# A vision-tower kernel: M formed first on GpSimd in two parts that TensorE adds, other pieces moved in the queues, five PSUM banks for the first expert tiles

## The chip, the cores and the metric

The kernel runs on all 8 NeuronCores of one Trainium2 chip as one program. Each core has a matrix engine (TensorE, PE in the profile), a vector engine (VectorE, DVE), an activation engine (ScalarE, ACT), GpSimd (POOL) and SyncE (SP), which issues the loads and stores here. Each engine works through its own queue in the order in which the program wrote it, and waits at semaphores. The metric is the device time of one execution in microseconds, that of the slowest core.

## The reference

For each of four images `x` (64 channels, 64 x 64 pixels), in float32:

```python
# 1. tokenizer: per-pixel 3x3 filter weights, applied to every channel
y = relu(bn(einsum('oc,bchw->bohw', conv1_w, x)))            # 64 -> 16
wdyn = einsum('ok,bkhw->bohw', conv2_w, y) + conv2_b          # 16 -> 9 taps
out = einsum('bckhw,bkhw->bchw', unfold3x3(x), wdyn)          # reshape: 4096 tokens of 64
# 2. class token in front; layer norm; two diagonal complex state space models,
#    one forward and one backward in the sequence; y = gelu(C x_state + D u); residual
# 3. layer norm; hidden = gelu(u @ W1 + b1) (64 -> 256); logits = hidden @ Wg + bg (8 experts)
#    the best expert's hidden @ Wd[e] + bd[e], weighted by its softmax; residual
```

Two cores share one image: each computes the tokens of its half of the sequence, and what it needs of the other half's state (the odd core works on a mirrored image).

## The kernel before

**Front.** Four quarters of the image are reduced by `conv1` on TensorE (`reduce`), ScalarE applies the ReLU, and `weigh(n)` makes the filter weights of three taps each; VectorE adds their bias (`add_bias`). The tokens come in four chunks, nine taps each. Per tap, VectorE multiplies weights and pixels (`multiply(n, k)`, line 367, one operand in PSUM) and TensorE transposes and accumulates the product (`add_up(n, k)`, line 450, four matmuls on the identity or a shifted identity). After a chunk ScalarE computes the moments of its tokens (`moments`, lines 593 and 598), GpSimd the inverse root (`norm`, line 724 the power), VectorE scales (`scale`, line 378), TensorE transposes back (`turn_out`, line 465) and ScalarE copies the result, `u` (`keep_u`). For the last chunk VectorE makes the statistics itself (lines 401 and 405).

Between the taps TensorE has the matrices of the state space model to build. GpSimd forms M (the input side, lines 778 to 782: two products and their difference) and N (the output side, line 797). TensorE turns M into `LV` (`enter_matrices`, line 485), into the carry (`carry_matrices`, line 511) and, with W1, into what `hidden_matrices` needs; `enter_other` (line 532) and `enter_own_first` (line 540) apply `LV` to u for the other half and the own half of the sequence. `token_matrices` (line 499) makes KI out of M0 and N.

`keep_warm` issues matmuls on a constant whose result nobody reads.

**Scan.** `enter_back`, `enter_forward` and `within` (lines 1007, 997, 1015) bring u into the states' basis, VectorE rotates, scans and turns back (`states`), `leave(d, i)` (line 1026) brings the states to the tokens, ScalarE applies the GELU, `turn_in(i)` (line 1051) transposes.

**Tiles.** Items 0 and 1 are the two halves of the core's tokens, in reversed order of place, eight tiles of 128 tokens each; item 2 is the class token with its pair. The tiles go through the banks in `TILE_ORDER`. `speak(i, t)` (line 1164) multiplies the hidden values of a tile with all experts' Wd into one PSUM bank (six matmuls: high and low parts); VectorE weighs the experts by the gate (`multiply(i, t)`, line 1511) and folds (`fold`, line 1522); GpSimd adds up the rest. Between item 0's tiles item 1 is prepared: VectorE scales it, `turn_out(1)` transposes, ScalarE copies the high part of u (`high_u`, line 1243), VectorE makes the low part (`low_u(1)`, line 1447, directly behind tile (0, 0)), `hide(1, h)` (line 1108) makes the hidden values in banks 0 and 1 and ScalarE activates them twice each (`activate`, lines 1254 and 1258), VectorE makes their low part (`part`, line 1456), and `judge(1)` (line 1121) the logits. `turn_gate(0)` and `add_bias(0)` bring item 0's gate to the experts' bias. `turn_in(2)` needs the class token's sum from GpSimd (line 1631).

All orders are written by hand; there is no planner.

Of the kernel before, what the change touches and what calls it, by code (L numbers as in the profile page):

```python
# [8 lines left out]
ALU = mybir.AluOpType  # L9
# [162 lines left out]
def front(nc, g, whole):  # L172

    with ExitStack() as ctx:
# [29 lines left out]
        M = sb("M", [128, 2, SLOTS, F])  # L204
# [16 lines left out]
        pM, pU = g.bank[5], g.bank[7]  # L221

# [10 lines left out]
        centred, m_made, n_made, diag_made = sem("centred"), sem("m_made"), sem("n_made"), sem("diag_made")  # L233
        whole_turn, rounded_again, turns_made = (sem(n) for n in ("whole_turn", "rounded_again", "turns_made"))
        w_out, w_used, w1_high = sem("w_out"), sem("w_used"), sem("w1_high")
        wd_high, wg_high = sem("wd_high"), sem("wg_high")
# [12 lines left out]
        def sync(sp):  # L249
# [4 lines left out]
            def rows(n):  # L254
                sp.dma_start(even[:, n], g.even_in.rearrange("p (n c j) -> p n c j", n=CHUNKS, c=CHANNELS)[:, n]).then_inc(even_in[n], 16)
                sp.dma_start(odd[:, n], g.odd_in.rearrange("p (n c j) -> p n c j", n=CHUNKS, c=CHANNELS)[:, n]).then_inc(odd_in[n], 16)
            rows(0)
            sp.dma_start(g.ident, g.consts_in[:, 0:128]).then_inc(ident_in, 16)
            sp.dma_start(g.consts[:, 128:], g.consts_in[:, 128:]).then_inc(consts_in, 16)
            sp.dma_start(ssm[:], g.ssm_in).then_inc(ssm_in, 16)  # L260
# [4 lines left out]
            sp.dma_start(g.bias[:], g.bias_in.rearrange("k (b c) -> k b c", b=BLOCKS)).then_inc(ffn_in, 16)  # L265
            sp.wait_ge(ffn_in, 32)

        def vector(v):
# [65 lines left out]
            def fine_angles():  # L334

                for d in range(2):
                    last = vec.scalar_tensor_tensor(out=part_turn[:, d, :], in0=steps4[:], scalar=fine[:, 1, d:d + 1],
                                                    in1=ang[:, d, :], op0=ALU.mult, op1=ALU.add)
                last.then_inc(whole_turn, 1)
# [41 lines left out]
            for n in range(CHUNKS):  # L381
                for k in range(TAPS):
# [5 lines left out]
                    if (n, k) == (0, 5):  # L388
                        fine_angles()
                    if (n, k) == (1, 1):  # L390
# [5 lines left out]
                    if (n, k) == (3, 7):  # L396
                        v.wait_ge(w1_high, 1)
                        vec.tensor_tensor(g.W1P[1][:], g.W1[:], g.W1P[0][:], ALU.subtract)
# [9 lines left out]
            v.wait_ge(ffn_in, 32)  # L408
            vec.tensor_copy(g.WgP[:, :, 0:EX], g.Wg).then_inc(wg_high, 1)
# [1343 lines left out]
```

## Time and profile before

| | |
|---|---|
| time, median of 3 runs | 134.22 us (134.04 to 134.24) |
| the profiled execution's own time | 134.02 us |
| its span (core 2, slowest) | 132.2 us (all cores 129.8 to 132.2) |
| TensorE matmul busy | 114.3 us, 86% |
| VectorE busy | 96.1 us, 73% |
| GpSimd busy | 58.9 us, 45% |
| ScalarE busy | 48.7 us, 37% |
| chain that ended last, by engine | PE 58%, DVE 15%, ACT 11%, DMA 6%, POOL 4%, issue 3% |

The span runs from the first to the last instruction of a core. The chain is followed back from the last instruction to what released each step. An engine's busy share is an average over stages with different limits, so it does not say by itself what bounds the kernel. In the rows, L450 is line 450 of the kernel before, and a bracket at the end of a row holds the idle time ahead of it and what ended that.

### The profile page before, as it was taken

The page shows a single profiled execution, that of the slowest core. Times are in us where ns is not written, and L with a number is a line of the kernel's source. Part 1 is how long each engine was busy: PE and PEld are TensorE (multiplying, and loading weights), DVE is VectorE, ACT ScalarE, POOL GpSimd, SP SyncE. Part 2 cuts the span into 40 slices and gives each one's busy share as a digit, 9 for nine tenths or more (in the row PEclk, how much of TensorE's full clock was granted, in tenths as well). Part 3 has the DMA queues.
Part 4 walks back from the last instruction along what each step waited for, and adds up shares of the span by engine and source line. Part 5 has one row for each costly group of instructions (what it writes and reads, how often), then busy time and mean ns, then how long its engine had stood idle before and what let it go on. Part 6 is the DMA issues. An engine that isn't in the chain of part 4 may idle for free.

```text
span 132.2 us, 1926 instructions; the slowest of 8 cores (129.8 to 132.2 us)
## 1 busy us (share of the span) xinstructions
PE 114.3 (86%) x601; PEld 86.9 (66%) x601; DVE 96.1 (73%) x271; ACT 48.7 (37%) x177; POOL 58.9 (45%) x121
## 2 busy tenths in 40 slices
PE   5976999999699699989999879993999969799840
PEld 2414979889599567968878639782866628456430
DVE  1893999959759167997915379578089893979983
ACT  4615008939949923080033136100215712200000
POOL 2758407987498699500000500045402660171480
PEclk9999559999999999999999999999599999999996
DMA  5699961000000000000000000000000010010101
GB/s 43 113 362 315 335 189 36 7 0 0 0 0 5 0 0 0 0 0 0 5 0 0 0 0 0 2 0 0 0 5 0 0 40 0 0 42 5 40 0 42
DMA packets 2829, 5.24 MB, mean 40 GB/s; under 512 B 322, under 2 KB 1218, under 8 KB 2818
## 3 DMA queue, kind: packets, MB, share of 16 engines
q1 hardware_dynamic: 2818, 5.11, 13.7%
q8 instruction: 5, 0.08, 0.3%
q14 instruction: 6, 0.05, 0.1%
HBM read 4.59 MB, written 0.52 MB: 39 GB/s over the span
## 4 chain that ended last, share of the span: by engine, by line
PE 58%; DVE 15%; ACT 11%; DMA 6%; POOL 4%; issue 3%; SPq 1%; POOLq 0%; ACTq 0%
PE bank L1164 11%; PE bank L450 11%; DMA a_img<-in_image 6%; PE bank L1026 4%; ACT a_sq L598 4%; PE bank L532 3%; PE bank L433 3%; POOL b_guess L1611 3%; PE bank L1015 2%; PE bank L1121 2%; DVE b_stats L1418 2%; PE bank L1051 2%; DVE b_half L1522 2%; PE bank L1149 2%; PE bank L499 2%
## 5 line engine op out<-in xcount | busy, mean ns | idle before, releaser
L1164 PE MATMUL bank<-WdP,b_hid 128*128 128x512 f32 (+1 forms) x102 | 28.0, 417 | 0.0
L1164 PEld LDWEIGHTS bank<-WdP,b_hid 128*128 128x128 f32 (+1 forms) x102 | 18.4, 190 | 5.1 <-issue 0.8
L367 DVE TENSOR_TENSOR a_prod<-bank,a_odd 128x512 f32<-128x512 f32 x24 | 15.6, 678 | 0.0
L1609 POOL TENSOR_SCALAR b_var<-b_mv 128x8 f32<-128x8 f32 (+1 forms) x3 | 0.7, 234 | 31.9 <-DVE b_mv L1422 31.9
L1511 DVE TENSOR_TENSOR b_ms<-bank,b_gate 128x512 f32<-128x512 f32 (+1 forms) x17 | 11.6, 685 | 1.8 <-PE bank L1164 1.3
L982 POOL TENSOR_TENSOR b_quarter<-b_half 128x256 f32<-128x256 f32 (+1 forms) x8 | 5.9, 740 | 15.6 <-DVE b_half L1522 15.5
L417 PE MATMUL bank<-a_idle 128*128 128x256 f32 (+1 forms) x18 | 8.8, 639 | 1.6 <-DVE a_y L288 1.6
L450 PE MATMUL bank<-consts,a_prod 128*128 128x128 f32 x48 | 8.6, 328 | 0.0
L367 DVE TENSOR_TENSOR a_prod<-bank,a_even 128x512 f32<-128x512 f32 x12 | 8.2, 680 | 0.1
L1522 DVE TENSOR_TENSOR b_half<-b_ms 128x256 f32<-128x256 f32 (+1 forms) x17 | 8.1, 482 | 0.1
L450 PEld LDWEIGHTS bank<-consts,a_prod 128*128 128x128 f32 x48 | 7.5, 216 | 0.5 <-DVE a_prod L367 0.2
L1026 PE MATMUL bank<-b_Z,N 128*128 128x256 f32 x32 | 7.6, 381 | 0.0
L450 PE MATMUL bank<-a_later,a_prod 128*128 128x128 f32 x48 | 7.5, 309 | 0.0
L450 PE MATMUL bank<-a_earlier,a_prod 128*128 128x128 f32 x48 | 7.5, 289 | 0.0
L417 PEld LDWEIGHTS bank<-a_idle 128*128 128x128 f32 x18 | 4.1, 244 | 4.8 <-issue 3.0
L598 ACT ACTIVATE a_sq<-bank,a_total 128x64 f32<-128x64 f32 x24 | 7.2, 325 | 0.1
L450 PEld LDWEIGHTS bank<-a_earlier,a_prod 128*128 128x128 f32 x48 | 6.9, 207 | 0.4 <-issue 0.2
L450 PEld LDWEIGHTS bank<-a_later,a_prod 128*128 128x128 f32 x48 | 6.8, 211 | 0.4 <-issue 0.4
L1233 ACT ACTIVATE b_y<-bank 128x256 f32<-128x256 f32 x8 | 3.0, 386 | 10.8 <-PE bank L1026 10.8
L1456 DVE TENSOR_TENSOR b_hid<-b_whole,b_hid 128x512 fp32r<-128x512 f32 (+1 forms) x10 | 6.6, 668 | 0.2
L1026 PEld LDWEIGHTS bank<-b_Z,N 128*128 128x128 f32 x32 | 5.9, 190 | 1.2 <-issue 0.5
L724 POOL TENSOR_TENSOR a_guess<-a_var,minus_half 128x8 f32<-128x8 f32 (+1 forms) x4 | 5.7, 1422 | 0.3
(265 smaller groups left out, 253.0 us busy)
## 6 DMA issues: line engine op xcount, KB each, us to landing
a_odd<-in_odd SPq DMA_DIRECT2D x4, 264.0 KB, 9.7
a_img<-in_image SPq DMA_DIRECT2D x2, 512.0 KB, 7.7
a_even<-in_even SPq DMA_DIRECT2D x4, 256.0 KB, 9.1
ffn<-in_ffn SPq DMA_DIRECT2D x1, 648.0 KB, 9.0
tokens<-b_res SPq DMA_DIRECT2D x4, 128.0 KB
a_ssm<-in_ssm SPq DMA_DIRECT2D x1, 320.0 KB, 6.6
consts<-in_consts SPq DMA_DIRECT2D x1, 132.0 KB, 6.5
bias<-in_bias SPq DMA_DIRECT2D x1, 128.0 KB, 10.8
```

The lines of the kernel that those rows point to most:

```text
L367: vec.tensor_tensor(prod[:, k], wdyn[:, k].unsqueeze(1).broadcast_to([128, CHANNELS, PAIRS]), there, ALU.mult).then_inc(filtered, 1)
L417: nc.tensor.matmul(pIdle[n][:, 0:columns], idle[:, 0:128], idle[:, 128:128 + columns], start=True, stop=True)
L433: last = nc.tensor.matmul(pWd[n][:, 0:3 * PAIRS].rearrange("p (m j) -> p m j", j=BLOCKS)[:, :, j], y[:, a:a + 128], w2, start=(j == 0), st ...
L450: last = nc.tensor.matmul(pS[n][:, 128 * b:128 * b + 128], part, moved, is_transpose=True, start=(k == 0 and b == 0), stop=(k == TAPS - 1 ...
L598: last = nc.scalar.activation(sq[:, t, :], pS[p - 1][:, F * t:F * t + F], ACT.Square, scale=-float(F), bias=total[p % 2][:, t:t + 1], accu ...
L724: gp.tensor_tensor(y_, x, g.minus_half[0:P, 0:T], ALU.pow).then_inc(newton, 1)
L982: nc.gpsimd.tensor_tensor(to[0:P, 0:T], a[:, :, 0], a[:, :, 1], ALU.add).then_inc(adding, 1)
L1026: last = nc.tensor.matmul(pY[2 * d + r][:, q], g.N[:, n, d, slot:slot + 2, :], before(Z[n], d)[:, q], start=False, stop=(n == 1), skip_gro ...
L1164: last = nc.tensor.matmul(pE[n % NE][0:P], hid[i][value][:, h, t % 2, 128 * (t // 2):128 * (t // 2) + P], WdP[weight][:, h, :], start=(k = ...
L1456: vec.tensor_tensor(hid[i][1][:, h, par, c], whole[:, h, par, c], hid[i][0][:, h, par, c], ALU.subtract).then_inc(parted, 1)
L1511: vec.tensor_tensor(ms[n % 2][0:P].rearrange("p (e f) -> p e f", e=EX), pE[n % NE][0:P].rearrange("p (e f) -> p e f", e=EX), gate[i][0:P, ...
L1522: vec.tensor_tensor(half[k % 2][0:P, t % 2], a[:, 0], a[:, 1], ALU.add).then_inc(folded, 1)
```

## The change

1. GpSimd: M is not formed as a difference any more. Its two products stay as two tensors, M[0] and M[1] (the sign of the second is turned in `coef`), and every matmul that took M is issued twice and accumulates. They are made ahead of `norm(0)`. The two LV matrices have a bank each (5 and 2), and the token matrices are made per direction in banks 5 and 6.
2. N: its forward half is formed ahead of `norm(3)`, its backward half behind the last scaling (`last_normed`). The low part of Wd moves from the end of the front on GpSimd behind the third `states`; ScalarE's cast of Wd moves to the end of its front; W1's low part and Wg's parts move on VectorE behind `states(FWD, 0)`.
3. TensorE's front: a fifth `keep_warm`, one more behind the reduction, `weigh(2)` behind tap (0, 1), matrices earlier, `turn_out(0)` later; the near half of `enter_other` and its end behind the last tap, and the three `keep_warm` there are gone.
4. VectorE and ScalarE: the fine angles ahead of the taps, `scale(0)` later, ScalarE's copies in a new order. Loads: the identity ahead of the first rows; `bias` with a semaphore of its own.
5. Scan: `enter_back(0)` ahead of `first_end`, `enter_forward(0)` and `within(FWD, 1)`.
6. Tiles: the first five tiles use banks 6, 4, 5, 0 and 1; from the sixth on it is three banks as before. `hide(1, 0)` waits until five tiles are weighed (`chosen`), and stands ahead of tile (0, 5) instead of (0, 4). `turn_gate(0)`, `turn_out(1)` and `add_bias(0)` stand behind tile (0, 4). VectorE's `part(1, 0, 0)` and `part(1, 0, 1)` both come behind tile (0, 5).

```diff
@@ TensorE, front
-            keep_warm(4, CH, 0)
+            keep_warm(5, CH, 0)
             for n in range(4):
                 reduce(n)
+            keep_warm(1, CH, 0)
             pe.wait_ge(idle_made, 2)
-            for n in range(3):
+            for n in range(2):
                 weigh(n)
+            pe.wait_ge(ident_in, 16)
             for n in range(CHUNKS):
                 for k in range(TAPS):
                     add_up(n, k)
-                    if (n, k) == (0, 3):
+                    if (n, k) == (0, 1):
+                        weigh(2)
+                    if (n, k) == (0, 7):
                         turn_in_ends()
                     if (n, k) == (1, 2):
+                        enter_matrices(0)
+                    if (n, k) == (1, 4):
+                        enter_matrices(1)
+                    if (n, k) == (1, 6):
+                        hidden_matrices()
+                    if (n, k) == (2, 0):
                         turn_out(0)
-                    if (n, k) == (1, 7):
-                        enter_matrices(0)
-                    if (n, k) == (2, 0):
-                        enter_matrices(1)
-                    if (n, k) == (2, 2):
+                    if (n, k) == (2, 3):
                         turn_out(1)
                     if (n, k) == (2, 5):
                         carry_matrices()
-                    if (n, k) in ((2, 6), (2, 7)):
-                        enter_other(True, k - 6)
-                    if (n, k) == (3, 1):
+                    if (n, k) == (3, 2):
                         turn_out(2)
-                    if (n, k) == (1, 8):
-                        hidden_matrices()
-                    if (n, k) in ((3, 6), (3, 7)):
-                        enter_other(False, k - 6)
-                    if (n, k) == (3, 8):
-                        enter_end(nc, g, OTHER).then_inc(g.entered_other, 1)
-            keep_warm(3, 256)
+                    if (n, k) in ((3, 4), (3, 5)):
+                        enter_other(True, k - 4)
+            for t in range(2):
+                enter_other(False, t)
+            enter_end(nc, g, OTHER).then_inc(g.entered_other, 1)
             turn_out(CHUNKS - 1)
             keep_warm(2, 256)
             enter_own_first()
-            token_matrices()
+            token_matrices(FWD)
             turn_out_last()
+            token_matrices(BWD)
@@ ScalarE, front
+            round_off(part_turn, whole_turn, rounded_again)
             act.wait_ge(turned_in, 1)
...
-            round_off(part_turn, whole_turn, rounded_again)
             moments(1)
-            keep_u(0)
             entering(0)
+            entering(1)
             act.wait_ge(g.first_made, 1)
...
+            keep_u(0)
             moments(2)
-            entering(1)
             keep_u(1)
@@ GpSimd, front
-            norm(0)
             pool.wait_ge(centred, 1)
...
-            gp.tensor_tensor(four(MP, 2), over(Bd[:, :, 0, :], 2), fan(k_(4)), ALU.mult)
-            tt(four(MQ, 2), over(Bd[:, :, 1, :], 2), fan(k_(5)), ALU.mult)
-            gp.tensor_tensor(M[:], four(MP, 2), four(MQ, 2), ALU.subtract)
+            gp.tensor_tensor(M[0][:], over(Bd[:, :, 0, :], 2), fan(k_(4)), ALU.mult).then_inc(parts_made, 1)
+            gp.tensor_tensor(M[1][:], over(Bd[:, :, 1, :], 2), fan(k_(5)), ALU.mult).then_inc(m_made, 1)
...
+            norm(0)
             norm(1)
...
+            gp.tensor_tensor(N[:, :, FWD, 1:1 + SLOTS, :], both(MP, FWD), both(MQ, FWD), ALU.subtract).then_inc(n_made, 1)
             norm(3)
...
-            pool.wait_ge(wd_high, 1)
-            gp.tensor_tensor(g.WdP[1][:], g.Wd, g.WdP[0][:], ALU.subtract)
+            pool.wait_ge(g.last_normed, 1)
+            gp.tensor_tensor(N[:, :, BWD, 0:SLOTS, :], both(MP, BWD), both(MQ, BWD), ALU.subtract).then_inc(n_made, 1)
@@ TensorE, scan and tiles
-    pE = (bank[6], bank[4], bank[5])
+    pE = (bank[6], bank[4], bank[5], bank[0], bank[1])
+    def speech(n):
+        return pE[n if n < 5 else (n - 5) % NE]
...
         def hide(i, h):
             if h == 0:
                 pe.wait_ge(u_made, i)
+            if i == 1 and h == 0:
+                pe.wait_ge(chosen, 5)
...
+        pe.wait_ge(g.u_made, 5)
+        enter_back(0)
         first_end()
+        enter_forward(0)
         pe.wait_ge(end_kept, 2)
         within(FWD, 1, True)
-        pe.wait_ge(g.u_made, 5)
-        enter_back(0)
-        enter_forward(0)
...
-            if i == 0 and t == 3:
-                turn_out(1)
-            if i == 0 and t == 4:
+            if i == 0 and t == 5:
                 hide(1, 0)
             if i == 0 and t == 6:
                 hide(1, 1)
             speak(i, t)
-            if i == 0 and t == 2:
+            if i == 0 and t == 4:
                 turn_gate(0)
-            if i == 0 and t == 3:
+                turn_out(1)
                 add_bias(0)
@@ GpSimd, tiles
+        pool.wait_ge(stated, 3)
+        pool.wait_ge(g.wd_high, 1)
+        gp.tensor_tensor(g.WdP[1][:], g.Wd, g.WdP[0][:], ALU.subtract)
         factors(0)
```

## Rows read from the trace of the kernel before

**Rows 1.** the cores view: span, mean granted TensorE clock.
```profile
core 2: 132.2 us, clock 0.951
```

**Rows 2.** the chain that ended last, core 2: start us, us, what.
```profile
15.49 3.48 PE bank L450 x16
...
27.39 0.89 PE bank L485 x8
...
30.39 1.62 ACT a_sq L593 x16
...
45.45 0.47 PE bank L450 x4
...
47.28 1.16 DVE a_last_stats L401 x8
...
49.11 0.59 DVE a_xn L378
...
65.25 1.73 PE bank L1026 x8
...
91.74 2.56 PE bank L1164 x6
...
98.65 2.95 PE bank L1164 x12
...
101.72 0.94 PE bank L1108 x6
```

**Rows 3.** windows, core 2: busy of each engine, granted clock third from last.
```profile
13.00:14.00 1.00, 1.00 (x9) 1.00 (x9) 0.96 (x3) 0.00 (x0) 0.84 (x6) 0.77 0.93 298
...
20.00:21.00 1.00, 1.00 (x9) 1.00 (x8) 1.00 (x3) 0.97 (x2) 0.74 (x2) 0.82 0.22 83
...
92.00:93.00 1.00, 1.00 (x4) 0.81 (x3) 0.33 (x3) 0.20 (x1) 0.39 (x2) 0.52 0.00 0
...
95.00:96.00 1.00, 1.00 (x5) 0.87 (x4) 0.00 (x0) 0.59 (x1) 0.00 (x0) 0.77 0.00 0
```

**Rows 4.** VectorE in order of time, front, core 2: start, us, work [idle before].
```profile
12.94 0.33 DVE L353 SCALAR_TENSOR_TENSOR bank<-bank,small 128x96 f32<-128x96 f32 x1 [2.04 <-PE bank L433]
...
18.05 1.41 DVE L337 SCALAR_TENSOR_TENSOR a_part_turn<-a_steps,a_fine,a_ang 128x513 f32<-128x513 f32 x2
...
37.77 0.69 DVE L378 TENSOR_TENSOR a_xn<-bank,a_factor 128x512 f32<-128x512 f32 x1 [2.23 <-POOL a_factor L734]
...
52.38 2.30 DVE L1398 TENSOR_TENSOR corr_last<-guess_last 128x8 f32<-128x8 f32 x1 [0.94 <-POOL guess_last L801]
```

**Rows 5.** GpSimd in order of time, front, core 2.
```profile
24.74 1.56 POOL L780 TENSOR_TENSOR a_M<-a_MP,a_MQ 128x640 f32<-128x640 f32 x1
...
34.68 0.20 POOL L722 TENSOR_SCALAR a_var<-a_var 128x8 f32<-128x8 f32 x1 [2.31 <-ACT a_sq L598]
...
37.69 2.33 POOL L689 TENSOR_TENSOR a_MP<-a_ssm,a_Pc 128x1280 f32<-128x1280 f32 x1
...
46.95 3.03 POOL L797 TENSOR_TENSOR N<-a_MP,a_MQ 128x640 f32<-128x640 f32 x2
```

**Rows 6.** TensorE in order of time, tiles, core 2.
```profile
91.53 0.21 PE L1043 MATMUL bank<-consts,small 64*2 64x64 f32 x1 [2.10 <-POOL small L1631]
```

**Rows 7.** VectorE in order of time, tiles, core 2.
```profile
96.02 0.69 DVE L1447 TENSOR_TENSOR b_u<-bank,b_u 128x512 fp32r<-128x512 f32 x1 [3.66 <-ACT b_u L1243]
...
96.63 0.68 DVE L1511 TENSOR_TENSOR b_ms<-bank,b_gate 128x512 f32<-128x512 f32 x1
...
97.75 0.69 DVE L1511 TENSOR_TENSOR b_ms<-bank,b_gate 128x512 f32<-128x512 f32 x1
```

**Rows 8.** ScalarE in order of time, tiles, core 2.
```profile
98.69 0.69 ACT L1254 ACTIVATE b_hid<-bank,small 128x512 fp32r<-128x512 f32 x1 [2.70 <-PE bank L1108]
...
99.27 0.68 ACT L1258 ACTIVATE b_whole<-bank,small 128x512 f32<-128x512 f32 x1
```

**Rows 9.** windows, core 0, tile stage.
```profile
92.00:93.00 1.00, 1.00 (x8) 0.75 (x7) 0.00 (x0) 0.00 (x0) 0.77 (x2) 1.00 0.09 16
```

More of the change, by code:

```diff
@@ L203, in front @@
         MP, MQ = (sb(n, [128, 2 * 2 * SLOTS, F]) for n in ("MP", "MQ"))
-        M = sb("M", [128, 2, SLOTS, F])
+        M = [sb(f"Mpart{m}", [128, 2, SLOTS, F]) for m in range(2)]
         M0 = sb("M0", [128, 2, 3, F])
@@ L332, in vector @@
             link(last)
[L334 to L339, printed above, removed]
+            for d in range(2):
+                last = vec.scalar_tensor_tensor(out=part_turn[:, d, :], in0=steps4[:], scalar=fine[:, 1, d:d + 1],
+                                                in1=ang[:, d, :], op0=ALU.mult, op1=ALU.add)
+            last.then_inc(whole_turn, 1)
             def centre_b():
@@ L440, in add_up @@
                 pe.wait_ge(filtered, n * TAPS + k + 1)
-                if n == 0 and k == 0:
-                    pe.wait_ge(ident_in, 16)
+                if n == 2 and k == 0:
+                    pe.wait_ge(w_used, 2)
                 if n == 0 and k == 3:
@@ L510, in carry_matrices @@
                 for n, (d, slot, to) in enumerate(ends):
-                    last = nc.tensor.matmul(pM[0:F, 128 * n:128 * n + 128], M[:, d, slot, :], to,
-                                            start=(n == 0), stop=(n == 3), skip_group_check=True)
+                    for m in range(2):
+                        last = nc.tensor.matmul(pM[0:F, 128 * n:128 * n + 128], M[m][:, d, slot, :], to,
+                                                start=(n + m == 0), stop=(n == 3 and m == 1), skip_group_check=True)
                 last.then_inc(w_out, 1)
@@ L517, in hidden_matrices @@
                 pe.wait_ge(m_made, 1)
-                pe.wait_ge(ffn_in, 32)
+                pe.wait_ge(ffn_in, 16)
                 nc.tensor.matmul(pHid[:, 0:HID], g.center, g.ffn[:, FFN["W1"]], start=True, stop=False, skip_group_check=True)
-                nc.tensor.matmul(pHid[0:F, HID:HID + 128], M[:, FWD, 4, :], g.ident, start=False, stop=True,
-                                 skip_group_check=True).then_inc(g.first_made, 1)
+                for m in range(2):
+                    last = nc.tensor.matmul(pHid[0:F, HID:HID + 128], M[m][:, FWD, 4, :], g.ident, start=False, stop=(m == 1),
+                                            skip_group_check=True)
+                last.then_inc(g.first_made, 1)
             def enter_other(far, t):
@@ L1145, in add_bias @@
             if i == 0:
+                pe.wait_ge(g.bias_here, 16)
                 pe.wait_ge(u_made, 1)
@@ L1163, in speak @@
                 for value, weight in PARTS:
-                    last = nc.tensor.matmul(pE[n % NE][0:P], hid[i][value][:, h, t % 2, 128 * (t // 2):128 * (t // 2) + P],
+                    last = nc.tensor.matmul(speech(n)[0:P], hid[i][value][:, h, t % 2, 128 * (t // 2):128 * (t // 2) + P],
                                             WdP[weight][:, h, :], start=(k == 0), stop=(k == 5))
```

100 lines of the change are left out of this document (50 added, 50 removed).

## The prediction, made blind

> **What bounds the kernel now.** I read four views in this order: the cores, the chain of work that ended last, the granted clock in one-microsecond windows, and the instructions of each engine in order of time. The cores [rows 1] say which one the page shows: core 2, which spans 132.2 us. The profiled execution took 134.02 us, so 1.8 us lie around the span; the median of the runs shown is 134.22 us, 0.2 above. All sums below are on core 2 and against 134.02.
>
> The chain [rows 2] is mostly TensorE. The reader should see two things in it. In the front, the first taps cost 3.48 us for four (0.87 each), against 0.47 for one later: the clock was at its lower level of 1.2 GHz then [rows 3]. And from the last scaling of the front (49.11 to 49.70) to `leave(BWD, 0)` at 65.25 TensorE has nearly no holes. VectorE's own stream shows where the front waits [rows 4]: 2.04 us before the first bias, 2.23 us before `scale(2)`, and a subtraction of eight columns that took 2.30 us while GpSimd wrote the low part of Wd. GpSimd explains the second [rows 5]: a norm takes it 3.1 us (34.68 to 37.77), and the norm of chunk 0 had to wait for M, whose last big step ends at 26.3.
>
> In the tile stage TensorE waits 2.10 us for GpSimd before `turn_in(2)` [rows 6], after which the clock is halved up to 95.75 or so [rows 3]; VectorE stands still for 3.66 us before `low_u(1)` [rows 7].
>
> **The change, front.** *Fine angles* move from between the taps into the 2.04 us hole at 10.9 us [rows 4]. Their 1.41 us [rows 4] fit, so the products of chunk 0 end 1.33 us sooner, at 20.2. The fifth filler matmul and the one behind the reduction stand in TensorE's waits for the image and for the ReLU; bounds 0 and 0.1 us, I take 0. The order of the loads delays the first rows by one load of 64 KB; VectorE needs them at 13.3, so I take 0. If the clock runs at 2.4 GHz or is low for only three microseconds, TensorE ends chunk 0 at 20.9 rather than 22.4. If it stays low until 20.2 as in core 2 [rows 3], TensorE (0.87 per tap) is the bound and ends at 22.3 as before.
>
> *M in two parts.* GpSimd drops a subtraction of 1.56 us [rows 5] and no longer has a norm ahead of M, which is ready at 17.5 + 2.5 = 20.0. In return each of the matrices made from M takes twice the matmuls: 0.89 us for an `enter_matrices` [rows 2] becomes 1.75. TensorE's order in chunk 1 is then nine taps of 0.48, two times 1.75 and about 0.86 for `hidden_matrices`. From 20.9 it reaches the transposition `turn_out(0)`, behind tap (2, 0), at 30.35. ScalarE's moments of chunk 1 now stand behind the copy that needs it, so they start at 30.5; before they started at 30.39 [rows 2]. So `scale(1)` comes sooner, but `scale(2)` at 37.85 instead of 37.77 [rows 4]. What the earlier M gives, the doubled matmuls and the copy queued behind them take back.
>
> *The last chunk.* VectorE's last product ends at 43.3 (before 43.5). TensorE has eight taps, one `turn_out` and two `enter_other` from 39.05: it ends the last tap at 45.2, where the statistics started at 47.28 [rows 2], because the other two `enter_other` and their wait for u went behind. The price moves: those 2.2 us now come after the last tap, but VectorE's statistics and the norm cover them. GpSimd is next late: norm 2 to 37.8, two products of 2.4, one half of N 1.5, norm 3 3.05 [rows 5], which gives 47.2. So `scale(3)` ends at 47.85 and not at 49.70: 1.85 us. Behind it comes the same TensorE work as before (a filler, the entering, both halves of the token matrices, `turn_out_last`, `enter_back`, `first_end`, `enter_forward`, `within`), less about 0.6 us of small waits for ScalarE. The last scale of VectorE, 5 us sooner since the 2.30 us are gone, was not on this path and gives nothing. The low part of Wd, 2.3 us by the stalled row in [rows 4], now runs on GpSimd after the third states, when VectorE only waits for the transposition of item 0; uncovered it would cost up to 2.3. VectorE's moved casts, 0.9 us at most, have the same cover. Best case: `leave(BWD, 0)` 2.45 us sooner.
>
> Against it: TensorE is now done with tap (3, 0) at 36.9 and waits for the product of (3, 1) until 39.05. The wait of 2.10 us in [rows 6] was followed by the half clock. Eight taps at 0.87 for some 3.5 us cost 1.75, and the statistics, then the bound, leave a gain of 0.9. With a low clock in chunk 0 as well (1.5 more) the gain is gone or turns to a loss of 0.5. Bounds -2.45 and +0.5; I take -1.2, nearer to the middle row, for the slowest core counts.
>
> The Trainium skill, "TensorE: Matmul & The Clock Gate", Part 4, says that work in transpose mode does not bring the clock to full. Taps are such transpositions, and the granted clock did come back to 1.00 during them at 20 us [rows 3], so the trace disagrees. By the rule the front would have half-speed taps throughout; it is a rival below.
>
> **The change, tiles.** Two banks more let the first five tiles run without waiting for VectorE. But `turn_gate(0)` and `turn_out(1)` are now behind the tile (0, 4), two tiles and one tile later, while VectorE's `low_u(1)`, which needs the result, still stands behind its first product. And `hide(1, 0)`, whose banks are now those of tiles 3 and 4, waits for the fifth product. On the times of before:
> - `turn_in(2)` ends at 91.74 as before. Three tiles follow: 2.56 at half clock [rows 2], then 2.1 (the clock comes back at 95.75), then 1.48 (2.95 for two, [rows 2]): 97.9. With `turn_gate` 0.2 and `turn_out` 0.55: 98.65.
> - ScalarE copies u: 99.3. Only then can `low_u(1)` run, before at 96.02 [rows 7]. It takes 0.6; then three products with folds at 1.12 each (96.63 to 97.75, [rows 7]), a small scale 0.15, and the fifth product 0.65: 104.0. These steps stand in fixed queues and follow one another.
> - TensorE has the bias (0.6) to do and is otherwise idle from 98.7 to 104.0. In its queue behind `hide(1, 0)` stand all later tiles. `hide(1, 0)` 1.3, ScalarE's four activations at 0.57 [rows 8] until 107.4, `hide(1, 1)` 1.1: 108.5. Before it ended at 101.72 + 0.94 = 102.66 [rows 2]: +5.9 us.
> - If the clock falls in this hole, longer than the 2.10 us after which it fell before, `hide(1, 0)` and half of a tile cost 1.2 more: +7.1. A core that keeps the full clock at 92, as core 0 did [rows 9], ends the three tiles 1.7 us sooner, but it had that before too (two tiles and both `turn` steps in the same stretch, 1.5 us): about +5.7.
> - After `hide(1, 1)` the queues are those of before (two tiles, `part`, `judge(1)`, the gate's chain, item 1 on three banks), and no stall there is long enough to absorb it.
>
> I take +6.5. The sum: 134.02 - 1.2 + 6.5 = 139.3 us. Bounds: 134.02 - 2.45 + 5.7 = 137.3 and 134.02 + 0.5 + 7.1 = 141.6.
>
> **Rivals.**
> - *The front gives nothing.* The doubled matmuls and the half clock take back all, as the bound +0.0 says: 134.02 + 6.5 = 140.5. For it: `scale(2)` does not move in my own working. Chance 0.20, inside the range.
> - *The five banks do their work, and the kernel is faster.* If the fifth product were done when TensorE reaches `hide(1, 0)`, at 99, the wait would cost nothing, and only the front would count: 134.02 - 1.2 = 132.8. That needs the copy of u by 94.2, where TensorE has just ended the third tile of the stage. The queues are against it: `turn_out(1)` stands two tiles behind. It decides from 5 us less than my walk. Chance 0.08; between, with no difference, 0.03.
> - *A second low stretch.* The clock stays low twice as long in the tile stage, as it did in the front of core 2 (13.5 to 20.2): another 1.5 us, 141.7 or more. Chance 0.05.
> - *Clock low in all transpositions.* 27 further taps at 0.87 against VectorE's 0.60 would give 27 x 0.27 = 7.3 us more, about 146. By the Trainium skill's rule named above; the rows speak against it. Chance 0.02.
>
> **How the numbers follow.** The forecast, 139.3, has 0.62; with the first rival 0.82 lies within 136.3 to 141.6, where I let the lower end go 1.0 below the bound for waits that I may have counted twice. This kernel's runs can't tell less than 0.2% from no change. Faster 0.08, same 0.03, slower 0.89.
>
> **What would show it.** In the profile after: a wait of VectorE before `low_u(1)` of about 6 to 7 us (3.66 before); a wait of TensorE before the first matmul of `hide(1, 0)` of 3 to 4 us, ended by a product of VectorE; low clock behind it. `scale(2)` within 0.5 us of 37.8; the last statistics at 45 to 47; `leave(BWD, 0)` at 63 to 65.5. I am wrong if `hide(1, 0)` starts without a wait, or if the front ends over 3 us sooner.

## The result

The changed kernel took 142.84 us (median of 4 runs, 142.60 to 143.18), the kernel before 134.23 us beside it (134.04 to 134.25): a ratio of 1.0652, with a 95% interval of 1.0622 to 1.0682. Here and below a ratio is taken against the kernel before in the same job, and leaves out executions in which one die of the chip ran slower at a lower clock or which were clearly slower than the same kernel's fastest, so it can differ a little from the ratio of the medians. The forecast was 139.3 us with a range of 136.3 to 141.6. It is slower, as forecast, but 1.2 us outside the range.

The profiled execution took 143.18 us. The cores view of the kernel after (these rows answer to [rows 1]) shows that the slowest core is now core 6; core 2 is 3.2 us shorter.

```profile
core 2: 138.2 us, clock 0.941
...
core 6: 141.4 us, clock 0.916
```

**The tile stage went as worked out.** These are TensorE's instructions of it in order of time, kernel after, core 6: start, duration, instruction, idle time before it and what ended that. They answer to [rows 6] and the end of [rows 2].

```profile
93.63 0.26 PE L1046 MATMUL bank<-consts,small 64*2 64x64 f32 x1 [2.10 <-POOL small L1644]
93.83 5.91 PE L1170 MATMUL bank<-WdP,b_hid 128*128 128x512 f32 x18
99.58 0.27 PE L1144 MATMUL bank<-consts,b_gate 128*64 128x128 f32 x1
99.69 0.60 PE L1078 MATMUL bank<-consts,b_xn 128*128 128x128 f32 x4
101.78 1.09 PE L1155 MATMUL bank<-bias,b_gT 64*128 64x512 f32 x2 [1.49 <-DVE b_u L1451]
105.90 1.65 PE L1113 MATMUL bank<-b_u,W1P 64*128 64x512 f32 x6 [3.03 <-issue]
107.48 2.93 PE L1170 MATMUL bank<-WdP,b_hid 128*128 128x512 f32 x6
```

The three tiles run as one block of 5.91 us (predicted 2.56 + 2.1 + 1.48 = 6.1; the prediction let the clock come back at 95.75, but its row, 0.77 from 95 to 96, puts that at 95.5), then come `turn_gate` (L1144) and `turn_out` (L1078). The bias waits 1.49 us and `hide(1, 0)` (L1113) 3.03 us more. VectorE, same core, gives the other side of the wait; the first row answers to [rows 7], where its wait was 3.66:

```profile
100.94 0.69 DVE L1451 TENSOR_TENSOR b_u<-bank,b_u 128x512 fp32r<-128x512 f32 x1 [6.47 <-ACT b_u L1247]
...
105.13 0.67 DVE L1515 TENSOR_TENSOR b_ms<-bank,b_gate 128x512 f32<-128x512 f32 x1
```

`low_u(1)` waited 6.47 us (predicted 6 to 7), and the fifth product ends at 105.8, 0.1 ahead of `hide(1, 0)`. "Issue" as the releaser hides what was waited for; that row of VectorE shows it. From `turn_in(2)` to the end of `hide(1, 1)` it was 11.09 us on core 2 before (9.6 on cores 0 and 4, which had the full clock there) and is 17.92 on core 6 now, 17.90 to 18.45 over all cores: +6.8 where +6.5 was taken.

**The front did not.** The chain that ended last, kernel after, core 6 (start, us, what), answers to [rows 2]:

```profile
3.13 11.56 DMA a_odd<-in_odd
...
33.60 1.75 ACT a_sq L592 x16
...
50.15 1.16 DVE a_last_stats L397 x8
...
67.38 1.73 PE bank L1029 x8
```

`leave(BWD, 0)` starts at 67.38 (before 65.25), 2.1 us later instead of 1.2 sooner; the moments of chunk 1 at 33.60 instead of 30.39 (predicted 30.5), the last statistics at 50.15 instead of 47.28. VectorE in order of time, kernel after, core 6, answers to [rows 4]; `scale(2)` is the second row, at 41.01 where 37.85 was predicted:

```profile
14.72 1.29 DVE L368 TENSOR_TENSOR a_prod<-bank,a_odd 128x512 f32<-128x512 f32 x2 [1.36 <-DMA a_odd<-in_odd]
...
41.01 0.69 DVE L379 TENSOR_TENSOR a_xn<-bank,a_factor 128x512 f32<-128x512 f32 x1 [4.28 <-POOL a_factor L734]
...
66.92 2.33 DVE L1551 CAST WgP<-ffn 128x16 fp32r<-128x16 f32 x1
```

TensorE, same core, in the taps of chunk 0, and ahead of tap (3, 1):

```profile
17.95 1.09 PE L442 MATMUL bank<-consts,a_prod 128*128 128x128 f32 x4
18.84 2.77 PE L442 MATMUL bank<-a_later,a_prod 128*128 128x128 f32 x12
...
42.35 1.98 PE L442 MATMUL bank<-consts,a_prod 128*128 128x128 f32 x8 [1.82 <-DVE a_prod L368]
```

The windows of the same core answer to [rows 3]; the granted clock is third from last:

```profile
21.00:22.00 1.00, 1.00 (x6) 1.00 (x5) 1.00 (x3) 0.00 (x0) 0.60 (x2) 0.51 0.23 79
22.00:23.00 1.00, 1.00 (x9) 0.67 (x7) 1.00 (x3) 0.00 (x0) 0.00 (x0) 1.00 0.07 25
39.00:40.00 1.00, 1.00 (x10) 1.00 (x10) 0.00 (x0) 1.00 (x2) 0.92 (x2) 1.00 0.00 0
42.00:43.00 1.00, 0.65 (x3) 0.65 (x4) 1.00 (x3) 0.97 (x8) 1.00 (x1) 0.73 0.00 0
95.00:96.00 1.00, 1.00 (x4) 0.81 (x3) 0.00 (x0) 0.00 (x0) 0.84 (x3) 0.50 0.00 0
107.00:108.00 1.00, 1.00 (x5) 0.50 (x2) 0.00 (x0) 0.45 (x1) 0.92 (x2) 0.50 0.00 0
110.00:111.00 1.00, 1.00 (x6) 0.60 (x7) 0.56 (x1) 0.00 (x0) 0.00 (x0) 0.63 0.39 131
```

While TensorE works there are four stretches at 1.2 GHz: 15 to 22 us, 42.5 to 46, 94 to 97, and 104 to 110.7. The last begins in the 3.03 us wait, so `hide(1, 0)` and the tile behind it run at half clock.

The ledger between the two profiled executions is closed: front, to the start of `leave(BWD, 0)`, +2.1 (core 6 against core 2 of before; the first matmul of it is at 67.22 and 65.08); tile stage +6.8; every other stretch up to the last matmul equal within 0.05 us; last matmul to the end of the span +0.3; sum 9.2, measured 143.18 - 134.02 = 9.16.

### The profile page after: what moved, and what is told of

Read it like the earlier page. It is cut to its first block, busy times and chain, and to the rows that moved or that the text cites. A ratio compares the mean times of both kernels' runs of the same rounds, so it can differ in the third digit from the quotient of the medians.

```text
span 141.4 us, 1977 instructions; the slowest of 8 cores (137.7 to 141.4 us)
## 1 busy us (share of the span) xinstructions
PE 119.6 (85%) x625; PEld 91.3 (65%) x625; DVE 96.0 (68%) x271; ACT 49.1 (35%) x178; POOL 58.1 (41%) x120
## 4 chain that ended last, share of the span: by engine, by line
PE 56%; DVE 15%; DMA 8%; issue 6%; POOL 6%; ACT 5%; SPq 2%; POOLq 0%; ACTq 0%
PE bank L442 12%; PE bank L1170 11%; DMA a_odd<-in_odd 8%; PE bank L1029 4%; PE bank L476 3%; POOL b_guess L1621 2%; PE bank L1113 2%; PE bank L1018 2%; ACT a_sq L597 2%; PE bank L1126 2%; PE bank L1155 2%; DVE b_stats L1422 2%; PE bank L1054 2%; DVE b_half L1526 2%; PE bank L1089 1%
## 5 line engine op out<-in xcount | busy, mean ns | idle before, releaser
L1170 PE MATMUL bank<-WdP,b_hid 128*128 128x512 f32 (+1 forms) x102 | 29.2, 434 | 0.0
L1170 PEld LDWEIGHTS bank<-WdP,b_hid 128*128 128x128 f32 (+1 forms) x102 | 19.6, 201 | 6.0 <-issue 1.1
L409 PE MATMUL bank<-a_idle 128*128 128x512 f32 (+1 forms) x16 | 8.4, 663 | 1.6 <-DVE a_y L291 1.6
L442 PE MATMUL bank<-a_later,a_prod 128*128 128x128 f32 x48 | 8.4, 329 | 0.0
L442 PEld LDWEIGHTS bank<-a_later,a_prod 128*128 128x128 f32 x48 | 7.9, 215 | 0.0
L1526 DVE TENSOR_TENSOR b_half<-b_ms 128x256 f32<-128x256 f32 (+1 forms) x17 | 7.5, 448 | 0.0
L379 DVE TENSOR_TENSOR a_xn<-bank,a_factor 128x512 f32<-128x512 f32 (+1 forms) x4 | 2.3, 580 | 7.6 <-POOL a_factor L734 7.6
L409 PEld LDWEIGHTS bank<-a_idle 128*128 128x128 f32 x16 | 3.4, 233 | 5.4 <-issue 3.7
L1635 POOL TENSOR_TENSOR WdP<-ffn,WdP 128x1024 fp32r<-128x1024 f32 x1 | 2.5, 2466 | 9.7 <-DVE b_Z L1380 9.7
## 6 DMA issues: line engine op xcount, KB each, us to landing
consts<-in_consts SPq DMA_DIRECT2D x1, 132.0 KB, 11.4
```

Source lines behind the costliest of these rows:

```text
L409: nc.tensor.matmul(pIdle[n][:, 0:columns], idle[:, 0:128], idle[:, 128:128 + columns], start=True, stop=True)
L442: last = nc.tensor.matmul(pS[n][:, 128 * b:128 * b + 128], part, moved, is_transpose=True, start=(k == 0 and b == 0), stop=(k == TAPS - 1 ...
L1170: last = nc.tensor.matmul(speech(n)[0:P], hid[i][value][:, h, t % 2, 128 * (t // 2):128 * (t // 2) + P], WdP[weight][:, h, :], start=(k == ...
L1526: vec.tensor_tensor(half[k % 2][0:P, t % 2], a[:, 0], a[:, 1], ALU.add).then_inc(folded, 1)
```

## The front, core by core

The slowest core sets the time, and the front now differs between cores. For each kernel: first product to the moments of chunk 0, from there to the moments of chunk 1, number of cores on which the clock fell ahead of or in tap (3, 1), and the start of `leave(BWD, 0)`, mean and latest of the eight cores of the profiled execution. The kernels from the third row on are experiments told below. f_fine, which differs in the order itself, is left out.

| kernel | chunk 0, us | chunk 0 to 1 | fell at (3, 1) | `leave` mean | latest |
|---|---|---|---|---|---|
| before | 9.15 to 9.33 on seven cores, one 10.54 | 7.8 | 0 | 64.6 | 65.1 |
| after | 8.35 on two, 9.85 on five, one 11.13 | 9.8 | 6 | 65.5 | 67.2 |
| tiles_before | 8.2 to 11.4 | 9.8 | 7 | 65.3 | 67.6 |
| f_fill | 8.2 to 9.9 | 9.8 | 0 | 63.9 | 65.0 |
| f_m_one, its repeat | 8.2 to 11.2 | 7.8 | 1, 2 | 62.6, 62.4 | 63.9, 64.8 |
| m_one | 8.2 to 11.6 | 7.8 | 0 | 62.7 | 64.4 |
| f_warm | 8.7 to 9.4 | 7.8 | 3 | 62.5 | 64.0 |
| f_loads | 8.2 to 12.0 | 9.8 | 4 | 65.0 | 68.0 |
| f_all | 8.2 to 10.8 | 7.8 | 0 | 62.4 | 63.5 |

Before, seven cores of eight agreed within 0.2 us in chunk 0, though their low stretches at 12 to 20 us were 3 to 7 us long: VectorE, with the fine angles between its products, was the bound. In the changed front VectorE is ahead, and TensorE's clock decides: 8.35 where the low stretch was short (core 2, clock back at 1.00 from 20 us), 9.85 where it lasted to 21 or 22. Core 6 adds odd rows that arrived late: VectorE waited 1.36 us for them. So chunk 0 became 0.8 us shorter on two cores and 0.7 or more longer on the slow ones.

TensorE also has more to do in this stretch than before. `weigh(2)` now stands behind tap (0, 1), so its eight thin products run among the taps of chunk 0; before, all 24 had run ahead of the first tap. The rows are TensorE's, in order of time, on core 2 of the kernel before, core 0 of the kernel after (low clock) and core 4 of tiles_before (full clock):

```profile
11.79 3.69 PE L433 MATMUL bank<-small,a_y 128*128 128x24 f32 x24 [1.00 <-ACT a_y L632]
...
14.60 1.74 PE L425 MATMUL bank<-small,a_y 128*128 128x24 f32 x8
...
14.92 0.97 PE L425 MATMUL bank<-small,a_y 128*128 128x24 f32 x8
```

Core 4 of tiles_before had no low stretch in chunk 0, and took 8.21 us. No run moved `weigh(2)` back, and the one that moved the fine angles back, f_fine, met a stall of another kind, so what each of the two moves did to chunk 0 is read from rows and not shown by an experiment.

## The experiments

**1. The two halves of the change, one without the other.** tiles_before takes the tile stage back, `part(1, 0, 0)` and `part(1, 0, 1)` of VectorE too, and keeps the new front:

```
-    pE = (bank[6], bank[4], bank[5], bank[0], bank[1])
+    pE = (bank[6], bank[4], bank[5])
...
-            if i == 1 and h == 0:
-                pe.wait_ge(chosen, 5)
...
-            if i == 0 and t == 5:
+            if i == 0 and t == 3:
+                turn_out(1)
+            if i == 0 and t == 4:
                 hide(1, 0)
...
-            if i == 0 and t == 4:
+            if i == 0 and t == 2:
                 turn_gate(0)
-                turn_out(1)
+            if i == 0 and t == 3:
                 add_bias(0)
```

> The changed kernel with the tile stage of before: three banks, turn_gate(0) behind tile (0, 2), turn_out(1) ahead of tile (0, 3), hide(1, 0) ahead of (0, 4), VectorE's parts as before. Theory 1 (the tile stage costs 6.8 us, the front 2.1 us, and they add): 142.84 - 6.8 = 136.0 us, between 135.6 and 136.5. From turn_in(2) to the end of hide(1, 1) 11.1 us again on the slow cores instead of 17.9. Rival (the later stage only exposes what the front did, or gives some back): over 137.5 us.

Measured: 136.14 us (135.82 to 136.62), ratio 1.0171, interval 1.0120 to 1.0223. So the new front alone makes the kernel slower, by 1.7%, where the prediction had it faster by 1.2 us.

tiles_after is the reverse: the kernel before with the new tile stage.

> The kernel before with only the new tile stage: five banks, the later turn_gate(0), turn_out(1) and hide(1, 0) with its wait for the fifth product, the moved parts. Theory 1 (the two losses add): 134.2 + 6.8 = 141.0 us, between 140.5 and 141.5; TensorE idle some 5 us between turn_out(1) and hide(1, 0). Rival (the front of the change makes the tile stage worse, by the low clock it starts in): under 140 us.

Measured: 141.20 us (141.14 to 141.61), ratio 1.0553, interval 1.0503 to 1.0603, which is 7.4 us; its stage, from `turn_in(2)` to the end of `hide(1, 1)`, took 16.7 to 18.5 us. 1.0171 x 1.0553 = 1.073 against 1.0652 for both: the halves add up, but for a difference of 0.008 that is no more than the intervals leave open.

**2. What in the tile stage costs.** turn_early keeps the five banks and the wait for the fifth product, and puts `turn_gate(0)`, `turn_out(1)` and `add_bias(0)` back between the tiles:

```
+            if i == 0 and t == 3:
+                turn_out(1)
             if i == 0 and t == 5:
                 hide(1, 0)
...
-            if i == 0 and t == 4:
+            if i == 0 and t == 2:
                 turn_gate(0)
-                turn_out(1)
+            if i == 0 and t == 3:
                 add_bias(0)
```

> The changed kernel with five banks and the wait of hide(1, 0) for the fifth product kept, but turn_gate(0), turn_out(1) and add_bias(0) at their old places (behind tile 2, ahead of tile 3, behind tile 3). Theory 1 (low_u(1) blocks VectorE until turn_out(1), and the fifth product follows): the fifth product then ends about 9.2 us after turn_in(2), not 12.3, and hide(1, 0) waits about 1.5 us for it: 142.84 - 4.3 = 138.5 us, between 137.8 and 139.3. Rival (the wait for the fifth product costs the same wherever the turns stand): 142 or more.

Measured: 138.45 us (137.01 to 139.41), ratio 1.0305, interval 1.0226 to 1.0383.

low_u_late leaves all of that where the change put it, and only moves VectorE's `low_u(1)` behind the fifth product:

```
                 statistics(2)
-                low_u(1)
...
             if i == 0 and t == 4:
+                low_u(1)
                 base(0)
```

> The changed kernel with one call moved on VectorE: low_u(1) from behind the first product to behind the fifth. TensorE's order is untouched. Theory 1 (the fifth product is late only because low_u(1) stands ahead of four products in VectorE's queue): the products follow their tiles, hide(1, 0) starts about 3.5 us sooner, and the clock has less time to fall: 138.5 us, between 137.9 and 139.6. Rival (the late turn_out(1) alone is the cause, since hide(1, 0) needs low_u(1) as well): under 1 us gained, 142 or more.

Measured: 137.91 us (137.51 to 138.49), ratio 1.0291, interval 1.0233 to 1.0348. TensorE in order of time, low_u_late, core 1:

```profile
93.62 5.99 PE L1170 MATMUL bank<-WdP,b_hid 128*128 128x512 f32 x18
99.45 0.27 PE L1144 MATMUL bank<-consts,b_gate 128*64 128x128 f32 x1
99.56 0.60 PE L1078 MATMUL bank<-consts,b_xn 128*128 128x128 f32 x4
101.65 0.66 PE L1155 MATMUL bank<-bias,b_gT 64*128 64x512 f32 x1 [1.49 <-DVE b_u L1451]
101.78 0.73 PE L1113 MATMUL bank<-b_u,W1P 64*128 64x512 f32 x2
...
105.96 0.97 PE L1113 MATMUL bank<-b_u,W1P 64*128 64x512 f32 x6 [0.81 <-ACT b_whole L1262]
```

The wait of 3.03 us ahead of `hide(1, 0)` is gone though both moved steps are as late as before: the four products ran while the transposition was awaited, and the stage took 13.4 us instead of 17.9 to 18.5. In turn_early it took 13.2 to 14.0. Either of two orders therefore takes away about two thirds of the loss; what is lost is the serial chain (late transposition, then `low_u(1)`, then four products), not either step by itself. A rest of 2.1 to 2.9 us stays in both. In low_u_late it is as long as TensorE's two waits shown above together: 1.49 us for `low_u(1)`, and 0.81 ahead of `hide(1, 1)` for ScalarE's activations, since one tile less stands between the two halves of `hide`. In turn_early the same reading gives 1.47 us for the fifth product and 0.78 ahead of `hide(1, 1)`, of 2.8 on core 5. That is a reading of rows; nothing here undid the banks and the wait for the fifth product alone.

**3. M in two parts.** f_m_one is tiles_before with M's two parts added by one GpSimd instruction, ahead of the norm, so that each product with M is one matmul again (three loops like the one shown; M[1]'s product counts up `parts_made` too, and M0 is copied from the sum):

```
-                    for m in range(2):
+                    for m in range(1):
...
-            pool.wait_ge(parts_made, 1)
+            pool.wait_ge(parts_made, 2)
+            gp.tensor_tensor(M[0][:], M[0][:], M[1][:], ALU.add).then_inc(m_made, 1)
```

> The kernel tiles_before (new front, old tile stage, 136.1 us, 1.017 of the kernel before) with M added on GpSimd again, one tensor, still made ahead of norm(0), and single matmuls on TensorE. Theory 2 (the doubled matmuls are what makes chunk 1 9.80 us long from moments to moments on every core, against 7.8 before): the distance falls by about 2.0 us, scale(2) comes 2 us sooner, and the time is 1.017 - 0.015 = 1.002 of the kernel before. Rival (M ready later takes it back, or chunk 1 is bound by ScalarE's copies): the distance stays above 9 us, ratio 1.01 or more.

Measured: 132.30 us (132.02 to 132.84), ratio 0.9844, interval 0.9796 to 0.9892, well under the expected 1.002. A repeat in a later job:

> The same kernel as f_m_one once more, as the base for the next two on their chip: a ratio of 0.984 again, within its interval.

Measured: 133.61 us, ratio 0.9924, interval 0.9887 to 0.9960. Both are faster than the kernel before, but the repeat lies outside the first interval, and the two intervals hardly overlap. Low stretches and late rows fell on other cores in each profiled execution, which may be why; it was not shown. The rows carry the mechanism better than either ratio: chunk 0 to chunk 1 takes 7.8 us instead of 9.8 on every core of both, and `leave(BWD, 0)` comes 2.7 to 2.9 us sooner on the mean of the cores than in tiles_before, and 2.0 to 2.2 sooner than in the kernel before. The same edit on the whole changed kernel:

> The changed kernel whole (its tile stage and five banks too), with M's two parts added by one GpSimd instruction ahead of norm(0), so that each product with M is one matmul again instead of two into the same bank. Theory (the doubled products are what costs the front: 2 us between moments(1) and moments(2), and through the wait before tap (3,1) a clock that falls there): the front gets back what it got back with the old tile stage, about 3.3% of the time before, so a ratio near 1.065 - 0.033 = 1.032, some 138.5 us where the kernel before has 134.2 (137.9 to 139.2); moments(1) to moments(2) 7.8 us, scale(2) to the last statistics 7.75 us on most cores, and the tile stage as in the changed kernel, 17.9 to 18.5 us from turn_in(2) to the end of hide(1,1). Rival (front and tile stage answer for each other's loss: with a late front the tile stage hides some of it, or the gain of one M needs the old tile stage): a ratio at or above 1.045.

Measured: 140.61 us (140.06 to 140.78), ratio 1.0445, interval 1.034 to 1.055. The interval begins just above the expected 1.032 and holds the rival's 1.045, so the ratio alone speaks more for the rival; the profile says why. The mean of `leave(BWD, 0)` went from 65.5 to 62.7, as with the old tile stage; the stage stayed at 16.9 to 18.3, and the mean span of the cores fell from 139.9 to 136.7 us. So the tile stage hides nothing of the front's loss. The time gained less than the 4.3 us expected, some 2.2 (2.8 by the ratios). The latest `leave` came 2.8 us sooner (64.4 against 67.2), on a core that again had late rows and a long low stretch; the 4.3 had been taken from one ratio, that of f_m_one, which its repeat did not reach. One M is worth 2 us of matmuls on each core, and the rest of its gain is a matter of the clock.

**4. The clock ahead of tap (3, 1).** f_fill is tiles_before with two filler matmuls in TensorE's wait, and M still in two parts:

```
                     add_up(n, k)
+                    if (n, k) == (3, 0):
+                        keep_warm(2, CH, 2)
```

> The kernel tiles_before with two filler matmuls of 512 columns on bank 0 behind tap (3, 0), where TensorE waits some 2 us for scale(2). Theory 3 (this wait brings the clock down at 40 us on seven of eight cores, and the half speed taps cost 1.4 us): granted clock 1.00 in 40 to 45, statistics 7.75 us after scale(2) on all cores instead of 9.2, ratio 1.017 - 0.010 = 1.007. Rival (the low stretch comes from elsewhere, or the slowest cores are set by the loads and the first stretch): ratio 1.015 or more, or the clock falls all the same.

Measured: 134.20 us, median of ten runs, ratio 0.9983, interval 0.9944 to 1.0022, 1.9% under tiles_before, more than the 1.0% expected. TensorE in order of time, f_fill, core 6:

```profile
38.80 1.88 PE L409 MATMUL bank<-a_idle 128*128 128x512 f32 x4
40.82 1.35 PE L442 MATMUL bank<-consts,a_prod 128*128 128x128 f32 x8
```

and its window at 42 to 43 us, where the changed kernel had 0.73 and then 0.50:

```profile
42.00:43.00 1.00, 1.00 (x11) 1.00 (x10) 1.00 (x2) 1.00 (x8) 1.00 (x1) 1.00 0.00 0
```

The fall is gone on all eight cores, and from `scale(2)` to the last statistics it takes 7.75 us on all, against 9.1 to 9.3 where it fell: 1.4 to 1.6 us each time, for two matmuls that lie in a wait. That is the "against it" of the prediction, confirmed in place and price (2.45 - 0.9 = 1.55). The other part of the 1.9% is not shown to be the fillers': this profiled execution also had no core with late odd rows.

With one M the same wait is there (core 3 of f_m_one), but the clock mostly stays:

```profile
40.23 1.34 PE L442 MATMUL bank<-consts,a_prod 128*128 128x128 f32 x8 [1.86 <-DVE a_prod L368]
```

The changed kernel waits 1.82 us there. Over all runs with the new front and M in two parts the clock fell on 30 cores of 40, with one M on 6 of 32 (f_fine, whose order differs, left out), with the filler on none of 16. So the length of the wait does not decide it alone. What does was not found.

**5. The order of the loads.** f_loads is tiles_before with the rows ahead of the identity and `ssm` behind the constants again.

```
-            sp.dma_start(g.ident, ...)
             rows(0)
-            sp.dma_start(ssm[:], g.ssm_in)
+            sp.dma_start(g.ident, ...)
             sp.dma_start(g.consts[:, 128:], ...)
+            sp.dma_start(ssm[:], g.ssm_in)
```

> The kernel tiles_before with the loads in the order of before: rows of chunk 0, then the identity, then consts, then ssm. Theory 4 (the identity ahead of the rows makes the second product of the slowest core late by 0.7 us or more): ratio 1.017 - 0.005 = 1.012, and the second product within 13.0 to 14.0 on all cores. Rival (the landing of the rows varies from core to core with either order, as on one core of the kernel before): ratio within 0.003 of 1.017.

Measured: 136.76 us (135.61 to 137.81), ratio 1.0143, interval 1.0073 to 1.0212, no different from tiles_before; the interval holds the theory's 1.012 too. The rows speak against the theory: the first product of the odd rows starts behind 14.0 us on four cores, the latest at 14.41 (one core there, at 14.87; none in the kernel before, 13.96). The old order of the loads does not make them punctual; why they are late was left open.

f_all puts one M, the filler and the old loads together on tiles_before.

> The kernel tiles_before with all three: one M, two fillers behind tap (3, 0), loads in the old order. If theories 2 and 3 hold and add: 1.017 - 0.015 - 0.010 - 0.002 = 0.990 of the kernel before, 132.4 us where that takes 133.7. Rival (behind the two losses stands the next bound, GpSimd's norms and N): 0.998 or more.

Measured: 132.75 us (median of ten runs), ratio 0.9869, interval 0.9834 to 0.9904: the same as f_m_one. It meets the expected 0.990, but not by the expected parts: one M alone gave more than 0.015, and the filler adds nothing to it. Both remove the same fall, so their gains don't add up.

**6. The fine angles.** f_fine is f_m_one with the two instructions back between VectorE's products:

```
+                    if (n, k) == (0, 5):
+                        fine_angles()
...
-            round_off(part_turn, whole_turn, rounded_again)
             act.wait_ge(turned_in, 1)
...
             last.then_inc(squared, 1)
+            round_off(part_turn, whole_turn, rounded_again)
```

> f_m_one with the fine angles (two VectorE instructions of 0.7 us) back between the fifth and the seventh product of chunk 0, and ScalarE's rounding of them behind its squares of the image's ends, as in the kernel before. Theory A (chunk 0 is bound by TensorE, because the granted clock is halved for 6 us of it on most cores; VectorE's 1.33 us are therefore worth nothing on the cores that set the time): moments(1) at the same 22 to 24 us on the slow cores, and the time within 0.3% of f_m_one. Theory B (the sum on record: VectorE is the bound and the hole takes the fine angles for nothing): moments(1) 1.3 us later on all cores, and a time 1.0% above f_m_one.

Measured: 135.54 us, ratio 1.0072, interval 1.0045 to 1.0098, 1.5% above the repeat of f_m_one. The moments of chunk 0 came at 25.3 to 28.0, some 4 us late: neither theory had that, so the run does not decide between them. VectorE in order of time, core 0 of f_fine:

```profile
17.04 3.10 DVE L340 SCALAR_TENSOR_TENSOR a_part_turn<-a_steps,a_fine,a_ang 128x513 f32<-128x513 f32 x2
```

and GpSimd on the same core:

```profile
16.66 1.26 POOL L781 TENSOR_TENSOR a_Mpart<-a_Bc,a_coef 128x640 f32<-128x640 f32 x1 [1.81 <-DVE a_Bc L348]
17.88 1.71 POOL L782 TENSOR_TENSOR a_Mpart<-a_Bc,a_coef 128x640 f32<-128x640 f32 x1
```

The two instructions took 1.41 us in the kernel before [rows 4], where GpSimd stood still from 15.0 to 20.2 us, and take 3.10 here, where its work on M runs beside them; then ScalarE's rounding (1.04 + 1.06 us) stands ahead of the moments. With the new order of GpSimd the fine angles can't stay where they were: the move is not free to leave out. The Trainium skill, "Trainium Architecture — The Big Picture", "What this means for kernel authors", says that VectorE and GpSimd contend for one pair of SBUF ports, as an exclusive lock. The rows agree: the products beside the same GpSimd work, which read one operand from PSUM, kept their 0.69 us.

**7. The clock in chunk 0.** f_warm is f_m_one with three filler matmuls more:

```
             for n in range(2):
                 weigh(n)
+                keep_warm(1, CH, 0)
...
                     add_up(n, k)
+                    if (n, k) == (0, 0):
+                        keep_warm(1, CH, 0)
```

> f_m_one with three filler matmuls of 512 columns more: one behind each of the two groups of thin products with w2 (24 columns at a time) ahead of the first tap, and one behind tap (0, 0). Theory A (chunk 0 is bound by TensorE at half clock from 13.5 to 20 us or so, because it does thin products and waits before that): with the clock kept up moments(1) comes at 20.4 to 20.7 us on all cores, where f_m_one has 20.4 to 23.8, leave(BWD, 0) at 60.5 to 61 on all cores rather than up to 63.9, and the time is 1.5 to 2.5% under f_m_one, a ratio near 0.965. Rival (the low stretch comes all the same, whatever TensorE does there, or the fillers delay the taps): the time of f_m_one or up to 1% above it, clock 0.50 for 3 to 6 us between 13 and 22.

Measured: 133.02 us (132.83 to 133.71), ratio 0.9905, interval 0.9872 to 0.9939, the same as its base at 0.9924. Its window on core 5, where f_m_one had 0.50 on the cores with a long stretch:

```profile
18.00:19.00 1.00, 1.00 (x10) 1.00 (x10) 1.00 (x3) 0.00 (x0) 0.56 (x1) 1.00 1.03 400
```

The clock was 1.00 from 12 to 24 us on all eight cores. The first half of the theory holds: fillers keep the clock up through the thin products and waits, and chunk 0 now takes 8.7 to 9.4 us on every core instead of 8.2 to 11.2. The second half falls: the fillers push `weigh(2)` and with it VectorE's third bias back, and cost the cores that had no long stretch 0.5 us. The spread is gone, the mean `leave(BWD, 0)` stays at 62.5, and the time is not measurably better.

The best versions measured are f_m_one, at 0.984 and 0.992 of the time before, and f_all, at 0.987, which can't be told from it.

## Why the prediction was half right

- **Tile stage, +6.5.** Measured +6.8 and, alone, 7.4. Each step stood: three tiles in a block, the wait for `low_u(1)` (6.47, predicted 6 to 7), the fixed queue up to the fifth product, no absorption behind it. The half clock after the wait, the upper bound of +7.1, was the usual case; with 1.2 us as its price, it should have been the value taken. The two experiments of part 2 show the chain itself, since either end of it can be untied.
- **Chunk 0 ends at 20.9 (the step that failed first).** Measured 23.79 on core 6, where the odd rows were late and the low clock lasted to 22; 22.3 to 23.0 on five others, 21.1 and 21.4 on the two best. The prediction named the low clock ("if it stays low until 20.2, TensorE is the bound") and took the other case. It read one core, with which six others agreed because VectorE hid the clock. It also left out of TensorE's queue what the change puts among the taps of chunk 0: `weigh(2)` (0.97 us, 1.74 at half clock), and `turn_in_ends` directly ahead of the last tap. And it put late rows at 0. From the first product on its walk has 20.9 - 13.3 = 7.6 us, where the two best cores took 8.35 and cores of tiles_before without any low stretch 8.21; its low-clock case has 9.0, where five cores took 9.85. On core 6: 0.7 that even the best cores took beyond the walk, 1.5 with the low clock, 1.3 with the late rows, less 0.6 because its first product came sooner, +2.9 us in all.
- **From chunk 0 to chunk 1: 9.6.** Measured 9.80 on all cores; the doubled matmuls were counted rightly. What they cost was not seen as a loss, because the early end of chunk 0 was to pay for it; undone, they gave back 2.0 us on each core.
- **Low clock ahead of tap (3, 1).** Named, priced at 1.75, net 1.55, and then averaged into a term. It came on six cores of eight and cost 1.4 to 1.6.
- **The sum.** The best case put `leave(BWD, 0)` at 65.1 - 2.45 = 62.6. Adding 2.9 (chunk 0), 0.2 + 0.1 (chunk 1 and its norm) and 1.5 (from `scale(2)` on, the low clock) gives 67.3; core 6 shows 67.2. The front term was -1.2 and measured +2.1; its upper bound of +0.5 held neither the late rows nor a low stretch to 22 together with the one at 42. That is 3.3 of the 3.9 us missed between 139.3 and 143.18; the tile stage and the end of the span are 0.3 each.
- **The low part of Wd under cover.** Right: `corr_last` fell from 2.30 us to 0.17, and the stall beside GpSimd hit a cast of 16 columns instead (2.33 us, shown above), where VectorE had 3.31 us to wait anyway.
- **Rivals.** "The front gives nothing" was nearest, and still too kind. "Five banks do their work" fell on the wait it was tied to. "Clock low in all transpositions" did not come: on core 6 TensorE had nothing but taps from 17.95 us to 22.7, the clock rose to 1.00 at 22, and the window at 39 to 40, again all taps, is at 1.00. The Trainium skill's "TensorE: Matmul & The Clock Gate", Part 4, says that transpose mode does not bring the clock to full; these rows disagree. "A second low stretch" did come, and in the tiles as it was put: the stretch behind the wait lasted 6.8 us on all eight cores, twice the one at 94, and one more came in the front. Its first 2.0 us on core 6 lay in the wait, and the stage stayed under the +7.1. The 141.7 given for this rival does not follow from its own terms: 134.02 - 1.2 + 7.1 + 1.5 = 141.4, inside the range.

## What to carry to other kernels

Ask of a step's finish time on how many cores it was seen and what hid its variation: when the engine that was the bound is relieved, the next one's clock and loads set the time of the slowest core, not of the mean. A step that waits behind a chain in fixed queues costs the whole chain; before moving the step, look for the one consumer that can be moved behind work that is ready. Splitting an operand to save a GpSimd instruction of 1.56 us doubled every matmul that reads it, which was the dearer of the two.

## What was not expected of the hardware

- The low stretch of the first taps comes in lengths that differ between cores and runs of one program: none on three cores of the repeat of f_m_one, 3.4 us on one, 6.8 on four.
- After a wait of 1.8 to 1.9 us ahead of the same instruction the clock fell on 30 of 40 cores in kernels with M in two parts and on 6 of 32 in kernels with one.
- Two VectorE instructions of 513 columns with all operands in SBUF went from 1.41 to 3.10 us beside GpSimd, and one of 16 columns took 2.33, where the next one of the same size took 0.17.
